# Latent attentions: the row sums of the softmax taken by GpSimd and VectorE in place of products with ones on TensorE

**Trace summary.** The page is one execution under the profiler, slowest core; times in us unless marked ns, Lnnn a source line. Parts: engine busy times, 40 slices in busy tenths (PEclk is TensorE's granted clock), DMA queues, the critical chain, the costliest instruction groups (busy, mean ns, idle before and its releaser), DMA issues.

```text
span 1400.4 us, 21542 instructions
## 1 busy us (share of the span) xinstructions
PE 1242.1 (89%) x8348; PEld 830.9 (59%) x8348; DVE 919.7 (66%) x1749; ACT 507.0 (36%) x1149; POOL 331.0 (24%) x316
## 2 busy tenths in 40 slices
PE   5868869999879999999899669997999786999998
PEld 3654546899755666665657435654566564556665
DVE  3876655776737666666767595775666767566666
ACT  3412323011123333333443224653433332455553
POOL 0000030655502333333203220000333300033332
PEclk9889979999979999999999896997999987899999
DMA  3020043000033444444330000000434200043442
GB/s 133 2 80 16 15 141 119 1 1 1 1 145 111 109 129 109 123 116 118 110 115 0 11 4 1 2 1 9 125 117 125 84 16 1 33 128 114 124 125 76
DMA packets 41511, 97.69 MB, mean 70 GB/s; under 512 B 5415, under 2 KB 18215, under 8 KB 39361
## 3 DMA queue, kind: packets, MB, share of 16 engines
q1 hardware_dynamic: 41408, 96.31, 22.4%
HBM read 94.88 MB, written 1.42 MB: 69 GB/s over the span
## 4 chain that ended last, share of the span: by engine, by line
PE 77%; DVE 14%; ACT 4%; issue 2%; POOL 1%; DMA 0%; SPq 0%; DVEq 0%; POOLq 0%; ACTq 0%
PE PS L1294 10%; PE PS L1295 10%; PE PS L1296 10%; PE PS L1315 4%; PE PS L1317 4%; PE PS L1316 4%; PE PS L921 3%; PE PS L939 2%; PE PS L1103 2%; PE PS L1906 2%; PE PS L1923 2%; PE PS L908 1%; PE PS L910 1%; PE PS L909 1%; PE PS L1521 1%
## 5 line engine op out<-in xcount | busy, mean ns | idle before, releaser
L1488 POOL TENSOR_TENSOR arena<-arena,m_g 128x512 f32<-128x512 f32 x144 | 184.2, 1280 | 441.8 <-DMA m_g<-gate_rows 253.1
L1294 PE MATMUL PS<-arena 128*128 128x512 f16 x640 | 245.7, 384 | 5.2 <-DVE arena L1425 2.1
L1295 PE MATMUL PS<-arena 128*128 128x512 f16 x640 | 245.5, 384 | 0.0
L1296 PE MATMUL PS<-arena 128*128 128x512 f16 x640 | 245.1, 383 | 0.0
L1315 PE MATMUL PS<-arena 128*128 128x256 f16 x640 | 174.5, 273 | 11.6 <-DVE arena L1445 9.8
L1317 PE MATMUL PS<-arena 128*128 128x256 f16 x640 | 174.4, 273 | 0.0
L1316 PE MATMUL PS<-arena 128*128 128x256 f16 x640 | 174.4, 273 | 0.0
L1428 DVE SCALAR_TENSOR_TENSOR arena<-arena,PS 128x512 f32<-128x512 f32 x116 | 79.7, 687 | 134.2 <-ACT arena L1385 134.2
L1385 ACT ACTIVATE arena<-PS 128x512 f32<-128x512 f32 x116 | 69.3, 597 | 263.9 <-PE PS L1296 263.9
L1445 DVE TENSOR_TENSOR arena<-arena 128x512 f16<-128x512 f32 x144 | 113.9, 791 | 2.4 <-ACT arena L1395 2.4
L1296 PEld LDWEIGHTS PS<-arena 128*128 128x128 f16 x640 | 63.2, 99 | 77.5 <-issue 3.5
(11 more groups left out here) (267 smaller groups left out, 2307.6 us busy)
## 6 DMA issues: line engine op xcount, KB each, us to landing
w_stage<-in_up SPq DMA_DIRECT2D x80, 256.0 KB, 2.8
m_g<-gate_rows SPq DMA_DIRECT2D x70, 256.0 KB, 4.1
arena<-in_heads SPq DMA_DIRECT2D x16, 1088.0 KB, 5.0
w_stage<-in_down SPq DMA_DIRECT2D x80, 128.0 KB, 3.9
m_g<-gate_rows SPq DMA_DIRECT2D x19, 512.0 KB, 3.9
m_g<-gate_rows SPq DMA_DIRECT2D x6, 448.0 KB, 4.4
m_g<-gate_rows SPq DMA_DIRECT2D x6, 384.0 KB, 4.0
m_g<-gate_rows SPq DMA_DIRECT2D x6, 320.0 KB, 4.0
```

Of the source, the lines that this page charges most:

```text
L1294: pe.matmul(to, w_hi, x_hi, start=(k == 0), stop=False)
L1295: pe.matmul(to, w_lo, x_hi, start=False, stop=False)
L1296: ins = pe.matmul(to, w_hi, x_lo, start=False, stop=(k == KT - 1))
L1488: pool.tensor_tensor(m_c[:, st % 2, :], m_b[:, st % LAG, :], m_g[:, st // 2 % 2, st % 2, :], ALU.mult).then_inc(s.c, 1)
```

**Old kernel.**

| what | before |
|---|---|
| median of 3 runs | 1402.94 us |
| profiled execution | 1403.32 us |
| span in its trace | 1400.4 us |
| mean granted TensorE clock | 0.938 |
| PE busy | 1242.1 us (89%) |
| DVE busy | 919.7 us (66%) |
| ACT busy | 507.0 us (36%) |
| POOL busy | 331.0 us (24%) |
| reciprocals of line 491 | 16, of 1.76 us each |

**Computes.**

```python
def _L0_xattn_ref(q, latent_kv, Wq, Wkv_expand, Wout):   # L3 is the same with its own weights
    H, NH, L = 256, 16, 64
    HD = H // NH
    b, sq, _ = q.shape
    sk = latent_kv.shape[1]
    qp = q @ Wq.T
    kv = latent_kv @ Wkv_expand.T
    k, v = jnp.split(kv, 2, axis=-1)
    qh, kh, vh = (split into heads: (b, NH, s, HD))
    scores = jnp.einsum('bhqd,bhkd->bhqk', qh, kh) / jnp.sqrt(HD)
    scores = jnp.where(causal, scores, jnp.finfo(scores.dtype).min)
    attn = jax.nn.softmax(scores, axis=-1)
    out = jnp.einsum('bhqk,bhkd->bhqd', attn, vh)
    return out.transpose(0, 2, 1, 3).reshape(b, sq, H) @ Wout.T

x = x + _L0_xattn_ref(_layernorm(x), ctx, ...)
...
x = x + _L3_xattn_ref(_layernorm(x), ctx, ...)
```

**Change tried.** The sums are no longer made by TensorE. For each tile GpSimd adds the upper 32 keys of each row to the lower 32, and the upper 16 of what is left to the lower 16; VectorE adds up the last 16 for a whole batch at once (`inverted`) and takes the reciprocal of 32 columns; GpSimd spreads each over the 16 columns of its head (`pool_spread`); TensorE transposes that into the half of the PSUM bank in which the sums used to stand; ScalarE copies it to SBUF (`inverse`); and VectorE multiplies as before. The hunks left out at the end shift semaphore counts of later stages alone.

```diff
@@ -201,8 +201,9 @@
         ln_xT_before = {0: 0, 2: 4, 3: 8, 4: 16, 6: 20, 7: 24}
         soft = Sems("soft", "sub p sums t_ps t y_ps x")
         turns_before = {n: 2 * NT * n for n in range(4)}
+        norms_before = {0: 0, 1: B, 2: B + 2 * NT, 3: B + 4 * NT}
         norm = Sems("norm", "pn")
-        lat = Sems("lat", "w zero kv_ps kv q_ps q_sb s o_ps ot")
+        lat = Sems("lat", "w zero kv_ps kv q_ps q_sb s one o_ps inv ot")
         att = {1: Sems("att1", "w0 w1 zero a_ps a al bt_ps bt e_ps e m_ps m f_ps f tab q_ps roped r s"),
                2: Sems("att2", "w0 w1 bt_ps bt e_ps e m_ps mh m f_ps f c_ps c dt_ps dt q s")}
         pre = [Sems("pre0", "w fold_ps fold ms r z zT_ps zT y_ps ssq rr z2 z2T_ps h gates"),
@@ -290,7 +291,11 @@
         lat_v = at_f[:, 0:B * D].rearrange("p (b c) -> p b c", b=B)
         lat_qs = at_f[:, B * D:B * D + B * QT * G * P].rearrange("p (b q g c) -> p b q g c", b=B, q=QT, g=G)
         lat_p, lat_pt = (a.rearrange("p q c -> p (q c)").rearrange("p (r c) -> p r c", r=4) for a in (at_p, at_pt))
-        lat_inv = at_o[:, 0, 0:D]
+        lat_sums, lat_inv = (at_o[:, 0, a:a + 4 * H].rearrange("p (d h) -> p d h", d=2) for a in (0, 4 * H))
+        lat_half = at_o[:, 0, 256:512].rearrange("p (h l) -> p h l", h=8)
+        lat_quarter = arena[:, 37888:37888 + 2 * 512].rearrange("p (d n r a l) -> p d n r a l", d=2, n=4, r=4, a=2)
+        lat_invT = at_o[:, 1, :].rearrange("p (q c) -> p q c", q=QT)
+        lat_one = [at_r[:, 1, a, 0:2, :].rearrange("p q c -> p (q c)") for a in range(2)]
         lat_oT = at_r[:, 0, 0, 0:2, :].rearrange("p q (g c) -> p q g c", g=G)
 
 
@@ -310,6 +315,31 @@
         def pool_latent(n):
             nc.gpsimd.memset(lat_v.rearrange("p b c -> p (b c)"), 0.0).then_inc(lat.zero, 1)
             pool_ln(2 * n)
+            for m in range(SETS):
+                b = m // 2
+                for i in range(2):
+                    r = lat_pair(m, i)
+                    rows = lat_p[:, r, :].rearrange("p (h l) -> p h l", l=L)
+                    nc.gpsimd.wait_ge(soft.p, turns_before[n] + 2 * m + i + 1)
+                    if n or m or i:
+                        nc.gpsimd.wait_ge(soft.sums, turns_before[n] + 2 * m + i)
+                    own["pool"].link(nc.gpsimd, nc.gpsimd.tensor_tensor(lat_half, rows[:, :, 0:L // 2], rows[:, :, L // 2:L], ALU.add))
+                    if b >= 2:
+                        nc.gpsimd.wait_ge(norm.pn, norms_before[n] + b - 1)
+                    first, second = (lat_half[:, :, a:a + L // 4].rearrange("p (n a) l -> p n a l", a=2) for a in (0, L // 4))
+                    nc.gpsimd.tensor_tensor(lat_quarter[:, b % 2, :, r, :, :], first, second, ALU.add).then_inc(soft.sums, 1)
+                if m % 2 == 0 and b:
+                    pool_spread(n, b - 1)
+            pool_spread(n, B - 1)
+
+        def pool_spread(n, b):
+
+            pool, again = nc.gpsimd, n // 3
+            pool.wait_ge(norm.pn, norms_before[n] + b + 1)
+            if b >= 2:
+                pool.wait_ge(lat.o_ps, NT * again + 2 * (b - 1))
+            inv = lat_inv[:, b % 2, :]
+            pool.tensor_copy(lat_one[b % 2].rearrange("p (h c) -> p h c", c=HD), over(inv, 2, HD)).then_inc(lat.one, 1)
 
         def pe_latent(n):
             pe, s, again, T0 = nc.tensor, lat, n // 3, turns_before[n]
@@ -365,13 +395,14 @@
                 pe.wait_ge(soft.t, T0 + 4 * b + 4)
                 if b:
                     pe.wait_ge(s.ot, NT * again + 2 * (b - 1) + q + 1)
-                for a in range(2):
-                    for g in range(G):
-                        for r in range(4):
-                            j = 4 * g + r
-                            weights = own_half[:, 0:2 * HD] if a else lat_v[:, b, j * 2 * HD:(j + 1) * 2 * HD]
-                            ins = pe.matmul(PS[32 * r:32 * r + 32, LAT_O[q], a * D + g * P:a * D + (g + 1) * P], weights,
-                                            lat_pt[:, r, (2 * q + g) * P:(2 * q + g + 1) * P], start=True, stop=True)
+                for g in range(G):
+                    for r in range(4):
+                        j = 4 * g + r
+                        pe.matmul(PS[32 * r:32 * r + 32, LAT_O[q], g * P:(g + 1) * P], lat_v[:, b, j * 2 * HD:(j + 1) * 2 * HD],
+                                  lat_pt[:, r, (2 * q + g) * P:(2 * q + g + 1) * P], start=True, stop=True)
+                pe.wait_ge(s.one, B * again + b + 1)
+                for g in range(G):
+                    ins = pe.transpose(PS[:, LAT_O[q], D + g * P:D + (g + 1) * P], lat_one[b % 2][:, (2 * q + g) * P:(2 * q + g + 1) * P], ident[:])
                 ins.then_inc(s.o_ps, 1)
 
             def output(b, q):
@@ -442,9 +473,18 @@
                     act.wait_ge(s.o_ps, NT * again + 2 * (m // 2))
                 act.activation(lat_pt[:, lat_pair(m, i), :], PS[:, LAT_T, :], ACT.Copy).then_inc(soft.t, 1)
 
-            for m in range(SETS + 1):
+            def inverse(b, q):
+                act.wait_ge(s.o_ps, NT * again + 2 * b + q + 1)
+                if b:
+                    act.wait_ge(s.ot, NT * again + 2 * (b - 1) + q + 1)
+                act.activation(lat_invT[:, q, :], PS[:, LAT_O[q], D:2 * D], ACT.Copy).then_inc(s.inv, 1)
+
+            for m in range(SETS + 2):
+                if m % 2 and m >= 3:
+                    for q in range(QT):
+                        inverse((m - 3) // 2, q)
                 for i in range(2):
-                    if m:
+                    if 1 <= m <= SETS:
                         evacuated(m - 1, i)
                 for i in range(2):
                     if m < SETS:
@@ -481,17 +521,23 @@
                 me.link(dve, dve.tensor_reduce(highest, scores, AX.X, ALU.max))
                 if m >= 2:
                     dve.wait_ge(soft.t_ps, T0 + 2 * m + i - 3)
+                    dve.wait_ge(soft.sums, T0 + 2 * m + i - 3)
                 dve.tensor_tensor(lat_p[:, r, :].rearrange("p (h l) -> p h l", l=L), scores, over(highest, 2, L),
                                   ALU.subtract).then_inc(soft.sub, 1)
 
+            def inverted(b):
+                dve.wait_ge(soft.sums, T0 + 4 * b + 4)
+                if b >= 2:
+                    dve.wait_ge(s.one, B * again + b - 1)
+                quarters = lat_quarter[:, b % 2].rearrange("p n r a l -> p (n r a) l")
+                me.link(dve, dve.tensor_reduce(lat_sums[:, b % 2, :], quarters, AX.X, ALU.add))
+                dve.reciprocal(lat_inv[:, b % 2, :], lat_sums[:, b % 2, :]).then_inc(norm.pn, 1)
+
             def normalised(b, q):
-                dve.wait_ge(s.o_ps, NT * again + 2 * b + q + 1)
-                if b or q:
-                    dve.wait_ge(s.ot, NT * again + 2 * b + q)
-                me.link(dve, dve.reciprocal(lat_inv, PS[:, LAT_O[q], D:2 * D]))
+                dve.wait_ge(s.inv, NT * again + 2 * b + q + 1)
                 if b:
                     dve.wait_ge(soft.y_ps, NT * n + 2 * (b - 1) + q + 1)
-                dve.tensor_tensor(lat_oT[:, q, :, :].rearrange("p g c -> p (g c)"), PS[:, LAT_O[q], 0:D], lat_inv, ALU.mult).then_inc(s.ot, 1)
+                dve.tensor_tensor(lat_oT[:, q, :, :].rearrange("p g c -> p (g c)"), PS[:, LAT_O[q], 0:D], lat_invT[:, q, :], ALU.mult).then_inc(s.ot, 1)
 
             def added(b, q):
                 dve.wait_ge(soft.y_ps, NT * n + 2 * b + q + 1)
@@ -510,6 +556,8 @@
                         softened(m, i)
                 if m < 2:
                     dve_up_lo(n, m)
+                if m % 2 == 0 and 2 <= m <= SETS:
+                    inverted(m // 2 - 1)
                 if m % 2 == 0 and m >= 4:
                     added((m - 4) // 2, 1)
...
```

More of the change, by code:

```diff
@@ L926, in transposed @@
                 half, q = EVENTS[e]
-                pe.wait_ge(norm.pn, 4 * b + e + 1)
+                pe.wait_ge(norm.pn, norms_before[1] + 4 * b + e + 1)
                 if b or e:
@@ L989, in normalised @@
                 half, q = EVENTS[e]
-                pool.wait_ge(soft.sums, 4 * b + e + 1)
+                pool.wait_ge(soft.sums, ROT_0 + 4 * b + e + 1)
                 p = at_p[:, q, half * 512:(half + 1) * 512].rearrange("p (h l) -> p h l", l=L)
@@ L1053, in build @@
         PLAIN_BANK = ((2, 6), (3, 4))
-        PLAIN_0, PLAIN_SUMS_0 = turns_before[2], turns_before[1]
+        PLAIN_0, PLAIN_NORM_0 = turns_before[2], norms_before[2]
         def plain_event(n):
@@ L1084, in transposed @@
                 b, half, q = plain_event(n)
-                pe.wait_ge(norm.pn, PLAIN_SUMS_0 + n + 1)
+                pe.wait_ge(norm.pn, PLAIN_NORM_0 + n + 1)
                 if n >= 2:
@@ L1143, in pool_plain @@
                 b, half, q = plain_event(n)
-                pool.wait_ge(soft.sums, PLAIN_SUMS_0 + n + 1)
+                pool.wait_ge(soft.sums, PLAIN_0 + n + 1)
                 p = plain_half(q, half).rearrange("p (h l) -> p h l", l=L)
```

**After the run.** The kernel now needs 0.75% more time.

| what | before | after |
|---|---|---|
| median | 1402.62 us (6 runs, 1399.33 to 1406.16) | 1416.38 us (6 runs, 1410.28 to 1418.81) |
| ratio to before | | 1.0075, 95% interval 1.0050 to 1.0101 |
| profiled execution | 1403.32 us | 1417.11 us |
| span in its trace | 1400.4 us | 1415.3 us |
| mean granted TensorE clock | 0.938 | 0.925 |

A forecast was written before the change was run, and what follows sets the result against it. VectorE was taken to bound the odd step. Three odd steps at 0.8 us more (2.4) less 2.8 at the end gave about -0.4 us an attention, twice; with a little for a lower clock, 1403.5 us, between 1398.5 and 1409.5.

The forecast's parts named there:

- VectorE bounds the odd step: Odd step of the latent attentions: 5.2 us from subtraction to next read; VectorE's load falls some 2.5 us a batch.
- the spread inverse is ready 2.9 us after the last subtraction: Odd step: exponential 0.65, additions on GpSimd 0.73 and 0.45, spread about 1.05 us; 2.9 us in all.
- TensorE's string behind it: Odd step, after the spread: transposes and products about 1.0 us, transposes and scores 2.07; read after 6.0 us, not 5.2.
- a lower clock that "may cost a little": After TensorE's new stop inside `values`: a lower clock may cost a little; no separate size given.
- the end of an attention comes 2.8 us sooner: End of each attention: without products with ones and both reciprocals, the last product comes about 2.8 us sooner.
- the two attentions together give nothing that can be measured: Both attentions: 2.4 us lost in odd steps less 2.8 gained at the end, about -0.4 us each.
- The rival that was named for slower: Spread of some 2.4 us, not 1.05: 5 us more an attention, 1413 us; slower in general had chance 0.30.

**Why the prediction was wrong.**

The forecast was 1403.5 us, no change, between 1398.5 and 1409.5 us. The change took 1416.38 us where the kernel before took 1402.62 (ratio 1.0075, 1.0050 to 1.0101).

**The main cause.** In the middle of an attention's odd step TensorE now waits for GpSimd's spread inverse, and the next scores stand behind that wait in TensorE's program. TensorE is idle for 2.85 to 3.6 us. In the second and third odd step its granted clock falls from 1.00 to 0.50 (2.4 to 1.2 GHz) over that wait; in the first it is at 0.50 already and stays there, where before the change it rose in mid-step while TensorE made the products with ones. The string that ends in the scores then takes 5.76 us in the first two odd steps and 4.78 us in the third, where it takes 3.26 us at the full clock. With additional products that keep TensorE busy up to the wait, and nothing else changed, the attentions went from 63.4 and 63.7 us to 56.7 and 56.2 us, and the kernel from a ratio of 1.0075 to one of 1.0009. With the same added in the first attention alone, that one took 56.95 us and the other 63.8 us, in one program.

**The account of an attention**, the first one: 57.74 us before; 49.34 us with all of the change but with constants for TensorE to transpose, so that it doesn't stop; 56.67 us with the wait and the clock held up; 63.43 us as it is. Without the stop the change is thus worth 8.4 us, the wait's length takes 7.3 of them back, and the low clock costs 6.8 us more, 6.4 of them in the three odd steps. The second attention had 60.9, 49.4, 56.2 and 63.7 us, where the low clock costs 7.5 us. Before the change an attention varies more than after it: in a second trace with the attentions unchanged they took 57.2 and 58.5 us. So the two attentions together lost between 8.5 and 12.2 us by these traces, and the medians of the kernel differ by 13.8 us.

**Step by step.**

- That VectorE bounds the odd step, and its load falls by some 2.5 us a batch: right. Before, the next scores lay ready for 1.0 us in the first odd step and 1.65 us in the second until VectorE read them; without a stop they were read after 2.3 us instead of 5.2 in the second and third (after 5.5 us in the first, at the low clock). Two reciprocals of 1.76 us gave way to a sum of 0.67 to 0.69 us and a reciprocal of 0.35 us.
- That the spread inverse is ready 2.9 us after the last subtraction: nearly, 2.6 us. The two additions took 0.72 and 0.46 us, as was said; the spread took 0.61 us and not 1.05.
- That TensorE's string behind it takes about 3.1 us, and the next scores are read after 6.0 us instead of 5.2: this is the step that failed. With the clock held up it was 3.26 us and 5.98 us; in the change it was 5.76 us and 8.44 us. The string was priced from rows at the full clock, though a stop of TensorE was put in front of it. The prediction had a lower clock that "may cost a little", and its sum left about 1.4 us for it in both attentions together (1402.9 less 0.8, and 1403.5 forecast); this term was mis-sized, and measured 6.8 and 7.5 us. The trace of the kernel before held rows to price it by, in the same attention: behind an idle time of 1.84 us the scores took 1.43 us and four transposes 1.06 us, against 1.16 and 0.66 us in the odd step.

```profile
48.06 0.66 PE L360 MATMUL PS<-ident,arena 128*128 128x128 f32 x4 [1.84 <-ACT arena L437]
48.65 1.43 PE L349 MATMUL PS<-arena 32*128 32x128 f32 x16
...
50.41 1.06 PE L360 MATMUL PS<-ident,arena 128*128 128x128 f32 x4
```

- That the end of an attention comes 2.8 us sooner: right in kind, 4.0 us in the first attention and 3.1 us in the second.
- That the two attentions together give nothing that can be measured: with the clock held up the kernel as a whole was level (ratio 1.0009, 0.9989 to 1.0029), but in part by luck. Its attentions were 1.0 and 4.7 us shorter in the traces, and the unchanged part between them 4.4 us longer. The rival that was named for slower, a spread of 2.4 us, didn't happen; the right rival was the clock.

**What else is in the number.** The first trace of the change also lost 7.1 us between the attentions, in untouched code. A second trace of the same kernel lost 0.1 us there, with the attentions at 63.3 and 64.5 us again and a ratio of 1.0073. Of the loss 4.8 us sit in one place of the unchanged code: 18.4 us of it ran at a granted clock of 0.66 in the first trace and 0.94 in the second. At the same place the kernel with TensorE kept busy had 0.65. So this part is a draw of each execution, and comes with and without the low clock in the attentions. Whether the change makes the dear draw more frequent is open: with TensorE kept busy in the first attention alone the median was 11.1 us below the change's, of which the traces show some 7 us.

**What to carry to other kernels.**

Before a wait is put into TensorE's program, look at what stands behind it in program order and at how long the engine will idle: price that string at the half clock, from rows of the trace where such a string ran at it, and not from the neat rows at the full clock. Work taken off a bounding engine gives its time back only if the chain that replaces it isn't waited for; 8.4 us an attention were there, and the wait and the low clock behind it took more than that back. Moving the wait behind the next scores gave 7.8 and 4.2 us an attention back and no more, as other operations stood behind it in its new place. Ask also what the removed work did for TensorE: before, its clock rose while it made the products with ones. A quick test for a loss of this kind is to fill the wait with idle products and read the granted clock: if the clock is up and the stage is shorter with more work in it, the clock was what it cost.

**What the runs showed of the hardware.**

- More work on TensorE made the kernel faster: with 288 further products in the two attentions (576 instructions in the trace), the granted clock there rose from 0.76 to 0.91 and 0.94, and the ratio to the kernel before fell from 1.0075 to 1.0009; with 144 of them, in the first attention alone, it was 1.0002.
- Without any stop, TensorE ran a whole odd step of 5.54 us at 0.50, busy throughout, when it had come into it at that clock; the same operations in the next odd step, entered at 1.00, took 2.30 us from subtraction to read.
- In one and the same kernel the clock's granted level differs from run to run in the same code: 18.4 us of it ran at 0.66 in one execution and at 0.94 in another, and held 127 or 174 instructions of TensorE. Ten runs of one kernel spread from 1395.05 us at a mean clock of 0.944 to 1406.07 us at 0.935. By the Trainium skill (TensorE: Matmul & The Clock Gate, "What's actually happening") the window in which activity is watched is free-running and doesn't reset when a kernel starts. The two traces agree with that, and can't prove it.
- GpSimd's copy of 32 values a partition, each spread over 16 columns, took 0.61 us for 128x512 float32 elements, less than its addition of 128x256 (0.74 us) and than its product of 128x512 with a spread operand (1.04 us in the changed kernel).
- GpSimd's additions kept their time next to a busy VectorE: 0.74 us for 128x256 in the attentions, where VectorE was busy for more than half of the time, and 0.73 us in another stage of the kernel before.
